# Two-layer graph network: order of GpSimd's work on the degree's root and the edge test, and the place of the setup

### Which function is being tuned?

```python
# layer 0
adj = adj + eye(N)
d = adj.sum(axis=2) ** (-0.5)                    # 0 where infinite
out = einsum('bnm,bme->bne', d[:, :, None] * adj * d[:, None, :], x @ W0) + b0
x = layernorm(x + out)
# layer 1
m_j, m_i = x @ W1[:D], x @ W1[D:]
pre = m_j[:, None, :, :] + m_i[:, :, None, :] + b1
msg = gelu(layernorm(pre, g1, be1))              # for every pair (i, j)
agg = einsum('bijo,bij->bio', msg, adjacency)
x = layernorm(x + layernorm(concat([x, agg]) @ W2 + b2, g2, be2))
```

### What does the change do?

The edge test moves from step 2 of a graph's preparation to step 4, where on GpSimd it stands behind the root of the degree (`root_of_x` at `S_X + 1`, which comes first in a step). `T_EXTRA` goes from 5 to 6: the gather for a block, called in the last step ahead of that block, is now called in the block's own first step. VectorE's setup is cut in three functions that are called at steps 3, 8 and 13 of the first graph's preparation; ScalarE waits only for the constants of GpSimd, and TensorE for the loads and the setup's flag where it first reads them. The split of `be1`, done three times before, is done once and copied.

```diff
@@ -71,7 +71,7 @@
 MSGS = 4
 
 
-S_XT, S_DEG, S_XB, S_AT, S_EDGE = 0, 0, 1, 1, 2
+S_XT, S_DEG, S_XB, S_AT, S_EDGE = 0, 0, 1, 1, 4
 S_X, S_SUP, S_PROD, S_PRE, S_CNT, S_CLS, S_POS, S_PLACE = 3, 5, 6, 8, 9, 10, 11, 12
 S_Y, S_H, S_HT, S_MIT, S_MJT, S_NRM = 9, 11, 12, 13, 14, 15
 S_V = (15, 15, 16, 16)
@@ -85,7 +85,7 @@
 NORM = 400
 
 SORT_FROM = 3
-T_RANK, T_ROOT, T_EXTRA = 3, 4, 5
+T_RANK, T_ROOT, T_EXTRA = 3, 4, 6
 R_RANK, R_ROOT, NR = 0, 1, 2
 
 A_ADJ, A_MJ, A_RANK, A_ROOT, ROW = 0, P, 2 * P, 2 * P + P // 2, 3 * P + P // 2
@@ -567,7 +567,7 @@
 
         @block.scalar
         def _(act):
-            act.wait_ge(s_setup, 1)
+            act.wait_ge(s_ident, N_IDENT)
 
             def prepare(a, q, s):
                 p = p_ps[:, 0, :]
@@ -768,49 +768,56 @@
                 for k in (1, 2):
                     step(dve.scalar_tensor_tensor(into, parts[0:3, k, :], ident[0:3, k:k + 1], into, ALU.mult, ALU.add))
 
-            dve.wait_ge(s_const, 16 * N_CONST)
             dve.wait_ge(s_ident, N_IDENT)
...
             step(dve.memset(x_v[:, :], 1.0))
 
...
-            dve.sem_inc(s_setup, 1)
+            def setup_weights():
+                dve.wait_ge(s_const, 16 * N_CONST)
+                for k in range(2):
+                    step(dve.reduce_sum(mean1[:, k:k + 1], w1_sb[:, k, :], AX.X))
+                step(dve.reduce_sum(mean1[:, 2:3], b1_all, AX.X))
+                step(dve.tensor_scalar(mean1[:, :], mean1[:, :], -1.0 / D, None, ALU.mult))
+                for k in range(2):
+                    step(dve.tensor_scalar(w1_sb[:, k, :], w1_sb[:, k, :], mean1[:, k:k + 1], None, ALU.add))
+                    step(dve.tensor_tensor(w1g_sb[:, k, :], w1_sb[:, k, :], g1_all, ALU.mult))
...
+                step(dve.scalar_tensor_tensor(lower[:, :], ident[:, :], float(MARK), lower[:, :], ALU.mult, ALU.add))
+                dve.sem_inc(s_setup, 1)
+
+            def setup_limits():
+                for k, cap in enumerate(FIRST_CAPS):
+                    dve.memset(first_slot[:, k:k + 1], float(MARK + cap + 1))
+                step(dve.tensor_copy(ident_b[:, :], ident[:, :]))
+                for k, limit in enumerate(LIMITS):
+                    last = dve.memset(limits[:, k:k + 1], float(limit))
...
+                step(dve.tensor_copy(o_slot[:, :], first_slot[:, :]))
+                step(dve.tensor_copy(o_slotT[:, :], first_slotT[:, :]))
+
+            def setup_splits():
+                for rows in (mi_split[:, :], b2_split[:, :], be_split[:, :, :]):
+                    step(dve.memset(rows, 0.0))
+                split(mi_split[0:3, :], b1_all)
+                split(b2_split[0:3, :], b2_all)
+                split(be_split[0:3, 0, 0:D], be1_all)
+                step(dve.tensor_copy(be_split[0:3, 1:3, :], be_split[0:3, 0:1, :].to_broadcast([3, 2, D + 1])))
+                dve.sem_inc(s_setup, 1)
+
 
             def last_run(a, e, n, s, slot):
 
@@ -1105,6 +1112,12 @@
 
             def alone():
                 for s in range(GC):
+                    if s == S_X:
+                        setup_weights()
+                    if s == S_PRE:
+                        setup_limits()
+                    if s == S_HT:
+                        setup_splits()
                     for slot in range(RUNS):
                         last_run(0, None, 0, s, slot)
                         prepare(0, 0, s, slot)
@@ -1118,7 +1131,6 @@
         @block.tensor
         def _(pe):
             pe.wait_ge(s_ident, N_IDENT)
-            pe.wait_ge(s_setup, 1)
             mm, transpose = nc.tensor.matmul, nc.tensor.transpose
 
             def prepare(a, q, s):
@@ -1141,6 +1153,8 @@
                         last.then_inc(p_fill, 1)
                 if s == S_SUP:
                     free(F_SUP)
+                    if is_int(a, 1):
+                        pe.wait_ge(s_const, 16 * N_CONST)
                     for it in range(TB):
                         last = mm(p[:, it * D:(it + 1) * D], xT[:, it * P:(it + 1) * P], w0_sb[:, :], start=True, stop=True)
                     last.then_inc(p_fill, 1)
@@ -1156,6 +1170,8 @@
                 for jt in range(TB):
                     if s == S_RANK[jt]:
                         if jt == 0:
+                            if is_int(a, 1):
+                                pe.wait_ge(s_setup, 1)
                             pe.wait_ge(p_edge, a + 1)
                             if not is_int(a, 1):
                                 pe.wait_ge(t_ev, a * (TB * NR) - (TB - 1) * NR)
@@ -1205,6 +1221,8 @@
                     mm(p, w1_sb[:, 0, :], hT[:, q, :], start=True, stop=True).then_inc(p_fill, 1)
                 if s in (S_MI, S_MJ):
                     free(F_MI if s == S_MI else F_MJ)
+                    if is_int(a, 1) and s == S_MJ:
+                        pe.wait_ge(s_setup, 2)
                     for it in range(TB):
                         dst = p[:, it * D:(it + 1) * D]
                         last = mm(dst, hT[:, q, it * P:(it + 1) * P], w1g_sb[:, 1 if s == S_MI else 0, :], start=True, stop=(s == S_MJ))
```

More of the change, by code:

```diff
@@ L769, in split @@
                     step(dve.scalar_tensor_tensor(into, parts[0:3, k, :], ident[0:3, k:k + 1], into, ALU.mult, ALU.add))
-            dve.wait_ge(s_const, 16 * N_CONST)
             dve.wait_ge(s_ident, N_IDENT)
[L773 to L794, removed]
-            step(dve.memset(x_v[:, :], 1.0))
@@ L797, in _ @@
[L797 to L810, removed]
@@ L811, in _ @@
-            step(dve.tensor_copy(o_slot[:, :], first_slot[:, :]))
-            step(dve.tensor_copy(o_slotT[:, :], first_slotT[:, :]))
-            dve.sem_inc(s_setup, 1)
+            step(dve.memset(x_v[:, :], 1.0))
+            def setup_weights():
[7 more added lines that the diff above has]
+                    step(dve.tensor_tensor(w1g_sb[:, k, :], w1_sb[:, k, :], g1_all, ALU.mult))
+                step(dve.tensor_scalar(b1_all, b1_all, mean1[:, 2:3], None, ALU.add))
+                step(dve.tensor_scalar(b1_col[:, :], b1_col[:, :], mean1[:, 2:3], None, ALU.add))
+                for k in range(2):
+                    step(dve.scalar_tensor_tensor(w1_sb[:, k, 0:D - 1], w1_sb[:, k, D - 1:D].to_broadcast([P, D - 1]), TURN, w1_sb[:, k, 0:D - 1],
+                                                  ALU.mult, ALU.add))
+                    step(dve.memset(w1_sb[:, k, D - 1:D], 0.0))
+                step(dve.scalar_tensor_tensor(b1_col[:, :], b1_all[:, D - 1:D], TURN, b1_col[:, :], ALU.mult, ALU.add))
+                step(dve.scalar_tensor_tensor(b1_col[:, :], ident[:, D - 1:D], 0.0, b1_col[:, :], ALU.is_equal, ALU.mult))
+                step(dve.tensor_tensor(b1_all, b1_all, g1_all, ALU.mult))
+                step(dve.scalar_tensor_tensor(lower[:, :], ident[:, :], float(MARK), lower[:, :], ALU.mult, ALU.add))
+                dve.sem_inc(s_setup, 1)
@@ new lines, in setup_limits @@
+            def setup_limits():
[4 more added lines that the diff above has]
+                    last = dve.memset(limits[:, k:k + 1], float(limit))
+                step(last)
+                step(dve.tensor_tensor(spot_caps[:, :, :], spots[:, :].unsqueeze(2).to_broadcast([P, TB, len(LIMITS)]),
+                                       limits[:, :].unsqueeze(1).to_broadcast([P, TB, len(LIMITS)]), ALU.is_lt))
+                step(dve.tensor_reduce(first_slotT[:, :], spot_caps[:, :, :], AX.X, ALU.add))
+                step(dve.tensor_scalar(first_slotT[:, :], first_slotT[:, :], float(MARK + CAPS[-1] + 1), None, ALU.add))
+                for m in range(EXTRA_TILES):
+                    step(dve.tensor_tensor(rest[:, :], slots[:, m * P:(m + 1) * P], ident[:, :], ALU.mult))
+                    step(dve.reduce_sum(slots_p[:, m:m + 1], rest[:, :], AX.X))
+                step(dve.tensor_copy(o_slot[:, :], first_slot[:, :]))
+                step(dve.tensor_copy(o_slotT[:, :], first_slotT[:, :]))
```

### Where does the old version spend its time?

One profiled execution on the slowest core, in us unless ns is written; L12 is line 12 of the kernel. 1 busy time (PEld: TensorE's weight loads), 2 busy tenths in 40 slices (PEclk: granted clock), 3 DMA queues, 4 the chain that ended last, 5 costly groups with the idle time before them and its releaser, 6 DMA issues.

```text
span 3829.9 us, 87330 instructions
## 1 busy us (share of the span) xinstructions
PE 3241.6 (85%) x26504; PEld 2970.4 (78%) x26505; DVE 2903.9 (76%) x6547; ACT 3115.1 (81%) x8326; POOL 2147.4 (56%) x2628
## 2 busy tenths in 40 slices
PE   3688888888879888888888988888988888888887
PEld 2588787878768787877877878787878778878877
DVE  3578777777778777877877877777877777878787
ACT  2688888878879788987888978888987888878887
POOL 2556664556645566554666555666555666555652
PEclk9899999999989999999999999999999999999999
DMA  1333232232322323323223223323222323223321
GB/s 36 107 99 104 94 112 75 91 98 92 110 79 84 98 93 109 102 80 96 98 89 108 96 82 98 106 87 115 84 89 91 112 88 115 79 85 98 99 89 44
DMA packets 284244, 355.69 MB, mean 93 GB/s; under 512 B 28208, under 2 KB 242736, under 8 KB 283696
## 3 DMA queue, kind: packets, MB, share of 16 engines
q1 hardware_dynamic: 250928, 231.55, 20.6%
q0 software_dynamic: 32768, 117.47, 8.1%
HBM read 223.09 MB, written 125.83 MB: 91 GB/s over the span
## 4 chain that ended last, share of the span: by engine, by line
PE 47%; POOL 19%; DVE 12%; issue 10%; ACT 9%; DVEq 1%; DMA 0%; ACTq 0%; SPq 0%; POOLq 0%; PEldq 0%
PE agg_even_ps L1297 8%; POOL table L508 7%; PE z_even_ps L1338 7%; PE z_odd_ps L1338 7%; POOL edge L473 6%; PE agg_odd_ps L1297 6%; PE p_ps L1153 4%; DVE pick L1063 3%; DVE spread L1092 2%; POOL rank_extra L524 2%; DVE msg L1038 2%; PE z_even_ps L1334 2%; PE z_odd_ps L1334 2%; ACT root L651 2%; ACT tmp L706 2%
## 5 line engine op out<-in xcount | busy, mean ns | idle before, releaser
L706 ACT ACTIVATE tmp<-nbr,r_sb 128x128 f32<-128x128 f32 x4224 | 1318.5, 389 | 25.0
L1063 DVE SCALAR_TENSOR_TENSOR pick<-rank,root_p 128x512 f32<-128x512 bf16 (+3 forms) x1536 | 846.8, 581 | 102.0 <-PE z_odd_ps L1338 53.6
L508 POOL DMA_INDIRECT table<-stage,row_id x512 | 740.9, 1447 | 170.5 <-issue 149.6
L1092 DVE SCALAR_TENSOR_TENSOR spread<-nbr 128x512 f32<-128x512 bf16 (+3 forms) x1536 | 823.3, 563 | 6.7 <-PE agg_even_ps L1297 5.5
L523 POOL COPY root_extra<-root_p 128x32 f32<-128x32 f32 (+4 forms) x768 | 360.5, 469 | 622.7 <-ACT root_p L665 622.7
L691 ACT ACTIVATE msg<-msg 128x768 f32<-128x768 f32 x768 | 647.1, 843 | 39.9 <-issue 20.0
L1297 PE MATMUL agg_odd_ps<-spread,msg 128*128 128x128 f32 x4608 | 583.8, 277 | 26.7 <-issue 19.1
L1338 PEld LDWEIGHTS z_even_ps<-mi_g,pick 128*128 128x128 f32 x4608 | 572.2, 193 | 27.6 <-issue 3.3
L1338 PEld LDWEIGHTS z_odd_ps<-mi_g,pick 128*128 128x128 f32 x4608 | 571.1, 193 | 26.0 <-issue 0.7
L1038 DVE TENSOR_TENSOR msg<-z_odd_ps,tmp 128x768 f32<-128x768 f32 x384 | 364.2, 949 | 296.0 <-ACT tmp L706 294.1
L1338 PE MATMUL z_odd_ps<-mi_g,pick 128*128 128x129 f32 x4608 | 582.4, 276 | 0.0
(11 more groups left out here) (213 smaller groups left out, 4671.0 us busy)
## 6 DMA issues: line engine op xcount, KB each, us to landing
nbr<-table SPq DMA_DIRECT2D x128, 640.0 KB, 4.8
adj_g<-in_adj SPq DMA_DIRECT2D x32, 1024.0 KB, 6.7
nbr_root<-table SPq DMA_DIRECT2D x128, 256.0 KB, 5.8
nbr_extra<-table SPq DMA_DIRECT2D x384, 70.0 KB
nbr_extra<-table SPq DMA_DIRECT2D x128, 90.0 KB
nbr_extra<-table SPq DMA_DIRECT2D x256, 40.0 KB
x_g<-in_x SPq DMA_DIRECT2D x32, 256.0 KB, 3.1
table<-stage,row_id POOLq DMA_INDIRECT x512
```

The source lines that it names most:

```text
L508: pool.indirect_dma_start(table[q], bass.IndirectOffsetOnAxis(ap=row_id[:, jt * TB + it:jt * TB + it + 1], axis=0), stage[:, jt, it, :], N ...
L706: last = act.activation(tmp[:, c % 2, n - FROM[u], :], half_row, ACT.Identity, scale=r_sb[:, c % 2, n - FROM[u]:n - FROM[u] + 1])
L1063: ins = dve.scalar_tensor_tensor(into.rearrange("p k n -> p (k n)"), rank[:, it % 2, span], float(MARK + t), root_p[:, it % 2, span], ALU. ...
L1092: ins = dve.scalar_tensor_tensor(into, ranks(nbr[:, it, jt:jt + count, A_RANK:A_ROOT]), float(MARK + t), nbr[:, it, jt:jt + count, A_ADJ:A ...
```

### How long did it take before?

| | before |
|---|---|
| time, median of 3 | 3824.88 us |
| profiled execution, its own time | 3831.64 us |
| its span | 3829.9 us |
| granted TensorE clock, mean | 0.956 of full |
| busy: PE, PEld | 3241.6 us (85%), 2970.4 us (78%) |
| busy: ACT, DVE, POOL | 3115.1 us (81%), 2903.9 us (76%), 2147.4 us (56%) |
| chain that ended last, by engine | PE 47%, POOL 19%, DVE 12%, issue 10%, ACT 9% |
| first ScalarE and TensorE work, released by the setup's flag | at 39.36 and 39.50 us |

### What happened to the run time?

New time over old: 0.9334, so faster.

The changed kernel takes 3570.66 us (median of 4 runs, 3569.95 to 3575.44), against 3826.23 us for the kernel before on the same chip: a ratio of 0.9334, 95% interval 0.9318 to 0.935, or 255.6 us less. The forecast was 3645 us, 3605 to 3715: the right direction, a gain too small by 76 us, and a range that misses.

The account below looks back on a forecast made before the run. It took GpSimd's queue, once per graph, as the bound. Of 174 us for steady graphs it counted 85%, 148, plus 26 for the start and 6 for the second graph: 3824.9 - 180 = 3645 us, range 3605 to 3715.

Parts of the forecast that it names:

- GpSimd's queue holds the kernel up once per graph, through root, sup and product: GpSimd runs the edge test before the degree's root; sup, then TensorE's product, wait for it, 180.8 us in all.
- The edge test hides behind the root: On GpSimd, the test moved behind the root ends near 1636.3; its users, the rank matmuls, come later, so no cost.
- The way to a slower kernel: Edge test stretches to some 16 us beside busy VectorE, delaying base addition and gather: about 3840 us; chance of slower 0.03.
- The gather's step is worth nothing: The gather of extra columns keeps its place between the same GpSimd operations in the loop, so it was given nothing.
- The start, 26 us, and the second graph, 6 us: Setup laid in: sup starts near 28, not 54.01, saving 26 us; second graph's start loses one edge test, counted 6.
- The next waits will take some of it back, so I count 85%: In the steady graphs, all engines being 80% busy, later waits reduce the 174 us gain to 148 us.
- The lowered clock behind the wait: TensorE's matmuls after the wait for sup: the prediction named no clock term, counting only the wait in the steady graphs.

### Why was the prediction right in its direction and too small?

The main cause of the 255.6 us is that the root of the degree no longer stands on GpSimd behind the 8 us edge test: with this order alone (and the gather's later step, worth nothing by itself) the kernel took 3600.5 us against 3830.8 (ratio 0.94). It acts on the steady graphs, which went from 116.27 to 108.70 us each. It ends two costs at once: TensorE's wait before the product with the adjacency, 164.1 us from the third graph's root to the 32nd's (29 intervals), and 59.9 us of matmuls at a lowered clock behind that wait. The new place of the setup alone gave 19.7 us.

The forecast was 3645 us, a gain of 180, and it failed in two terms of its sum: it put the lowered clock at nothing, and it took 15% off for waits that would take the gain back.

- **GpSimd's queue holds the kernel up once per graph, through root, sup and product: right.** The wait of the product for sup, 164.1 us over the 29 intervals of neighbouring graphs, fell to nothing. The sum took 7 us off the 180.8 of the whole span for the first graphs; the waits of the first two were 10.0.
- **The edge test hides behind the root: right.** It ends at 1513.1, 2 us ahead of the rank matmuls, and took 7.61 us beside a busy VectorE, where it had taken 7.96. The way to a slower kernel, which was to come about if the test stretched to some 16 us, did not open. Its 3840 us also do not follow from its terms: 1 us more in each of some 30 graphs, less 32 us at the start, is about 3823.
- **The gather's step is worth nothing: right.** With it put back the kernel took 3574.2 us, the same ratio to before as the whole change.
- **The start, 26 us, and the second graph, 6 us: right.** The scaled operand of the first product, sup, began 26.2 us earlier (54.01 to 27.80), and the second root 31.8 us earlier (123.21 to 91.41). The third gained 4.3 us more.
- **"The next waits will take some of it back, so I count 85%": wrong, the smaller of the two.** It took 26 us off 174. TensorE's other idle time took back 4.6 of 224.0 us. The reason given was that all engines are 80% busy; they were 85, 81 and 76%, and GpSimd, which held the root, 56%. During the wait ScalarE and VectorE stood still too (9.86 and 8.49 us in the graph read), and so all three could move up together. That this is why so little was taken back is my reading of the traces; no run separates it.
- **The lowered clock behind the wait, put at nothing without a reason: wrong, the larger of the two.** The sum valued the wait at TensorE's idle time alone. In the trace of before the product's first 16 records take 3.78 us and its later 16 take 1.95, and the clock granted in the 3.7 us behind the wait is 0.50, then 0.83 for 4.1 us: (1 - 0.50) x 3.7 + (1 - 0.83) x 4.1 = 2.5 us of lost work in that graph; the measured loss over the 29 intervals is 59.9 us of PE's busy time, 2.1 a graph. The kernel before with 24 matmuls that nobody reads put ahead of each product, and nothing else changed, lost 61.9 us of that busy time and ran 41.8 us faster (3788.9 against 3830.8); most of what is missing went where the added matmuls, 5.25 us, outlasted the wait. The Trainium skill describes the same in "TensorE: Matmul & The Clock Gate", section "HAM oscillation — how this bites in real kernels": idle gaps between bursts bring the clock to half rate, so that the matmuls after a gap pay as well. This trace agrees, with the 0.50 behind 6.4 idle us.

The corrected sum for the traces: 31.8 of the start, 4.3 of the third graph, 164.1 of wait and 59.9 of clock, less 4.6 given back, and 0.9 of the last graphs: 256.4 us, against 256.3 between the two spans. It closes by construction, as the 4.6 are what was left over in the same stretch; it shows how the gain divides and is no test of the terms. Without the 15% the forecast would have been 3619 us, inside its range but still 48 us too slow; the clock is the term that was needed.

### What carries over to other kernels?

When an in-order engine holds a small operation that others wait for and a long one that nobody needs yet, look at when the long one's first reader needs it; here a swap of two steps was worth 6%. Price a stall that stops TensorE by its idle time plus the slow matmuls behind it: compare the same matmul right after the stall and later (3.78 against 1.95 us), or read the granted clock of the stretches behind it. Before discounting the gain for "the next wait", look whether the other engines worked during the stall: here they stood still too, and 219.4 of 224.0 us came in. This is one case, and one where they worked was not measured.

### What did the runs show of the hardware?

Work that nobody reads can pay: 24 more fp32 matmuls of 128x128 in 30 graphs, 162.2 us of PE's time in the stretch measured, made the kernel before 41.8 us faster, as TensorE's granted clock stayed at 1.00 through the wait in the graph read, and its mean rose from 0.956 to 0.981. What the work takes beyond the wait is lost: in five graphs that waited less than its 5.25 us, that was 16.6 us.

GpSimd's edge test was not slower beside a busy VectorE (7.61 and 7.96 us for four tiles in the graphs read; 1923 ns on average after and 1995 before, 1912 and 1909 ns in the median). Other small operations did grow. VectorE's dis operation went from 163 to 489 ns on average, in the place where it now runs beside the test; over 32 graphs that is 10.5 us of busy time. VectorE's `pick` grew from 581 to 598 ns on average, 26.5 us over 1536 of them, and GpSimd's root of the degree from 1675 to 1857 ns in the median. What this costs in time was not separated, and what stretches them was not tried.
